# Offset-sampled convolution on one core: statistics read in three pieces, first spreading product split, the second group's masks made on GpSimd

## The chip, the cores and the metric

The program runs on 1 core of one Trainium2 chip. The metric is the device time of one execution in microseconds (us), lower is better. Engines are called as the profile calls them: PE is TensorE (PEld its weight loads), DVE is VectorE, ACT is ScalarE, POOL is GpSimd, SP is SyncE, which here only issues DMAs.

## The reference, cut to what matters

Input `x` is 8 x 32 x 32 x 32 (samples, channels, rows, columns), all f32. Each of the 256 planes is normalised by its own mean and variance, a 3x3 convolution of the normalised input gives two offsets per point, and the normalised plane is sampled bilinearly at the point plus its offsets. The result is added to `x`.

```python
g = _gn(x)                                   # per plane: (x - mean) / sqrt(var + 1e-5)
offs = conv3x3(g, W_off).reshape(B * C, H * W, 2)   # 64 output channels: y and x offset of each plane
cy = clip(offs[..., 0] + gy, 0, H - 1); cx = clip(offs[..., 1] + gx, 0, W - 1)
v_t = v_lt + fy * (v_rt - v_lt)              # four neighbours in g, at floor and ceil of cy, cx
v_b = v_lb + fy * (v_rb - v_lb)
return x + (v_t + fx * (v_b - v_t))
```

## The kernel before

The kernel assumes that all offsets are smaller than 1 in size, so that the four neighbours of a point lie among the nine points around it. It checks that at the end (`overs`, `over1`, `far`) and has a slow branch for the other case, which does not run here.

Three layouts of `x` are loaded. `xs` (128 partitions = 4 samples x 32 channels, two groups of samples g = 0, 1) serves the statistics alone. `xr` has the rows cut for the convolution (one sample has 512 columns), with partition = row phase and channel. `xb` has the points and a border for the sampling. Loads of `xr` and `xb` come in five pieces: samples 0, 1, 2-3, 4-5, 6-7 (`LOADS`). SP issues all loads in one written order (lines 207 to 222), and all DMAs of SP share one queue.

The statistics of group g run on DVE in `stats(g)` (lines 465 to 472): `bn_stats` on each half of `xs`, `bn_aggr`, then mean and variance are readied. POOL raises the variance to the power -1/2 (`power(g)`, line 289, tile `std`). `masked(g)` (lines 474 to 481, on DVE) makes three 128x4 masks RSTD, SHIFT and GAIN; `spread(g)` on PE (lines 648 to 653) multiplies them with constant 0/1 matrices (`spr`), one product for each layout: layout 0 is that of `xr`, layout 1 that of `xb`. Its results are copied from PSUM to `coef` by `coefs` or `all_coefs` on DVE (lines 483 to 490).

After that each sample b goes through a pipeline over four engines, in orders that are written out by hand:

- `normalise(b)` makes `xc` from `xr` and `coef` (DVE line 496 for sample 0, ACT line 357 for the others); `zero_rows(b)` on POOL (line 284) zeroes the two border rows.
- The convolution on PE (line 678): 3 products of 128x512 in f32 for a sample, each recorded as two matmuls.
- `tables(b)` (line 266) and `mixed_table(b)` (line 270), on POOL for samples 1 to 7, build difference tables of the points in `tab`; a shifted copy is made by ACT (line 363) or by a DMA from `tab` to `tab` (line 227).
- `signs(b)` on ACT (line 380) writes the positive parts of the offsets to `pos`. `choose_x(b)` (line 506) and `choose_y(b)` (line 512) on DVE pick table entries by them.
- `take_ox(b)` (line 524) on DVE multiplies by the x offset, POOL adds (`add_vertical`, line 293, for sample 0; `add_vertical_and_both`, line 305), `take_oy(b)` (line 528) multiplies by the y offset, `finish(b)` (line 534) forms the result, and SP stores it.

Each engine executes its list in order, so an instruction that waits holds up all that stand behind it. PE computes sample 0, sample 1, then `spread(1)`, then samples 2 to 7. On POOL the order around the change is `tables(1)`, `zero_rows(1)`, `mixed_table(1)`, `tables(2)`, `power(1)`, `zero_rows(2)`, `mixed_table(2)`, `tables(3)`, `zero_rows(3)`, `mixed_table(3)`, `add_vertical(0)`. On DVE it is `choose_x(0)`, `masked(1)`, `choose_y(0)`, `take_ox(0)`, `all_coefs(1)`, `choose_x(1)`, `choose_y(1)`, `take_oy(0)`, `take_ox(1)`; `take_oy(0)` waits for `add_vertical(0)` of POOL:

```python
def take_oy(b):
    dve.wait_ge(s_adds, b + 1 if b < LAST else B + 1)
    nc.vector.tensor_tensor(msel[:, b], offsets(b, 0), msel[:, b], ALU.mult).then_inc(s_ver, 1)
```

Of the kernel before, what the change touches and what calls it, by code (L numbers as in the profile page):

```python
# [25 lines left out]
ALU = mybir.AluOpType  # L26
# [3 lines left out]
B, C, H, W = 8, 32, 32, 32  # L30
O = 2 * C
TAPS = 3
P = 128
GROUPS, PER_GROUP = 2, P // C
HALF = H * W // 2
# [20 lines left out]
COEF_BANK = (4, 3), (4, 4)  # L56
COEF_READ = (1, 2), (3, 3)
# [11 lines left out]
def sampled_conv(nc, x, x_conv, x_point, w_conv, spread_map, grid, out):  # L69
    ctx = ExitStack()  # L70
    with ctx:  # L71
        def sb(name, shape, dt=F32):
            return ctx.enter_context(nc.sbuf_tensor(name, shape, dt))

        def sem(name):
            return ctx.enter_context(nc.semaphore(name))
# [8 lines left out]
        bn6 = sb("bn6", [P, GROUPS, 2, 6])  # L85
# [49 lines left out]
        s_x = [[sem(f"s_x{g}{h}") for h in range(2)] for g in range(GROUPS)]  # L135
# [56 lines left out]
        def _(sp):  # L192
# [5 lines left out]
            def load_point(i):  # L198
                at = slice(LOADS[i][0], sum(LOADS[i]))
                sp.dma_start(xb[:, at].rearrange("p b r w -> p (b r w)"),  # L200
                             x_point[:, at].rearrange("p b r w -> p (b r w)")).then_inc(s_xb[i], 16)

            def load_half(g, h):
                at = slice(h * HALF, (h + 1) * HALF)
                sp.dma_start(xs[:, g, at], xs_src[:, g, at]).then_inc(s_x[g][h], 16)

            load_half(0, 0)
            load_half(0, 1)
# [3 lines left out]
            load_point(0)  # L212
            load_conv(1)
            load_point(1)
            load_half(1, 0)
            load_half(1, 1)
# [57 lines left out]
        def _(pool):  # L274
# [46 lines left out]
            power(1)  # L321
            zero_rows(2)
# [127 lines left out]
        def _(dve):  # L450
# [13 lines left out]
            def stats(g):  # L464
                for h in range(2):
                    dve.wait_ge(s_x[g][h], 16)
                    done = mark(nc.vector.bn_stats(bn6[:, g, h, :], xs[:, g, h * HALF:(h + 1) * HALF]))  # L467
                dve.wait_ge(s_dve, done)
                nc.vector.bn_aggr(mv[:, g, :], bn6[:, g].rearrange("p h s -> p (h s)")).then_inc(s_mv, 1)
# [13 lines left out]
            def coefs(g, layout):  # L483
                dve.wait_ge(s_spread, 2 * g + layout + 1)
                nc.vector.tensor_copy(coef[:, g, layout].rearrange("p t b -> p (t b)"), coef_ps[g][layout]).then_inc(s_coef, 1)

            def all_coefs(g):
                dve.wait_ge(s_spread, 2 * g + 2)
                nc.vector.tensor_copy(coef[:, g].rearrange("p l t b -> p l (t b)"), ps[:, COEF_BANK[g][0], :, 0:SCALARS])\
                  .then_inc(s_coef, 1)  # L490
# [62 lines left out]
            masked(1)  # L553
            y_chosen = choose_y(0, x_chosen)
            take_ox(0, y_chosen)
            all_coefs(1)
# [90 lines left out]
        def _(pe):  # L647
            def spread(g):
                pe.wait_ge(s_mask, 3 * g + 3)
                pe.wait_ge(s_spr, 16)  # L650
                for layout in range(2):
                    nc.tensor.matmul(coef_ps[g][layout], meet[:, layout, :], mask[:, g].rearrange("p t b -> p (t b)"),  # L652
                                     start=True, stop=True).then_inc(s_spread, 1)
# [91 lines left out]
```

## Time and profile before

| | us |
|---|---|
| time, median of 3 runs (42.86, 43.02, 46.01) | 43.02 |
| time of the profiled execution | 43.15 |
| its span, first to last instruction | 41.4 |
| time around the span (43.15 - 41.4) | 1.75 |
| busy in the span: DVE / PE / ACT / POOL | 33.0 / 30.9 / 27.4 / 25.6 |

All times of the profile count from the start of the span. A row of the timeline gives the start, the duration, the engine, the line, the operation with its output and input, and in brackets the idle time of that engine before it with what ended it. SPq is SP's queue, where a row is the issue of a DMA and not its transfer. One row can stand for several instructions (x2), and instructions of one engine overlap a little, so that a start can lie some hundredths before the end of the row ahead.

### The profile page before, as it was taken

How to read it: one execution, taken by the hardware profiler on the slowest of the kernel's cores; microseconds unless marked ns; L12 is line 12 of the kernel's file. 1: busy time of each engine (PE TensorE's matmuls, PEld its weight loads, DVE VectorE, ACT ScalarE, POOL GpSimd, SP SyncE). 2: the span in 40 equal slices, each digit the busy share in tenths (PEclk: the TensorE clock that was granted, in tenths of full speed). 3: DMA queues.
4: the chain of work that ended last, by engine and by line, in shares of the span. 5: the costliest groups of instructions: out<-in, count | busy, mean ns of one | idle time of the engine just before them, and what ended most of it. 6: DMA issues, size and time to landing. Idle time of an engine off the chain costs nothing.

```text
span 41.4 us, 454 instructions
## 1 busy us (share of the span) xinstructions
PE 30.9 (75%) x74; PEld 11.8 (29%) x74; DVE 33.0 (80%) x69; ACT 27.4 (66%) x55; POOL 25.6 (62%) x39
## 2 busy tenths in 40 slices
PE   0899996989999999999999999999999400000010
PEld 0342413343334363334443144333342000000010
DVE  1406734896949899989999999999989999999810
ACT  2910000037078999979299499799999999589800
POOL 3000050008999799999999999999999128083000
PEclk9999999999999999999999999999999999995555
DMA  0199979999999993021004303000640431201270
GB/s 0 38 347 263 287 181 342 319 390 382 415 362 439 377 431 147 0 85 50 0 0 143 119 0 117 18 0 0 236 161 8 148 114 48 79 0 54 72 249 5
DMA packets 4178, 6.64 MB, mean 161 GB/s; under 512 B 464, under 2 KB 2640, under 8 KB 4176
## 3 DMA queue, kind: packets, MB, share of 16 engines
q1 hardware_dynamic: 4176, 6.62, 45.6%
q14 instruction: 2, 0.02, 0.2%
HBM read 4.88 MB, written 1.05 MB: 143 GB/s over the span
## 4 chain that ended last, share of the span: by engine, by line
PE 31%; DVE 16%; DMA 14%; POOL 12%; issue 11%; ACT 7%; ACTq 3%; SPq 1%; DVEq 0%; POOLq 0%
PE ps L678 29%; DMA xs<-x 8%; DMA tab<-tab 6%; POOL tab L270 4%; ACT wx L404 3%; POOL tab L266 3%; POOL tab L305 3%; DVE tab L506 3%; ACTq L71 2%; DVE res L534 2%; PE ps L652 2%; ACT xc L357 2%; DVE tab L512 2%; DVE bn L467 2%; POOL xc L284 1%
## 5 line engine op out<-in xcount | busy, mean ns | idle before, releaser
L678 PE MATMUL ps<-xc,wt 128*128 128x512 f32 x48 | 23.7, 646 | 0.2 <-DVE xc L500 0.2
L678 PEld LDWEIGHTS ps<-xc,wt 128*128 128x128 f32 x48 | 8.8, 189 | 13.8 <-issue 11.8
L266 POOL TENSOR_TENSOR tab<-xb 128x612 f32<-128x612 f32 x7 | 8.8, 1255 | 3.2 <-DMA xb<-x_point 3.2
L357 ACT ACTIVATE xc<-xr,coef 128x512 f32<-128x512 f32 x7 | 5.6, 811 | 6.8 <-DMA xr<-x_conv 6.7
L506 DVE COPY_PREDICATED tab<-pos,tab 128x768 f32<-128x768 uint32 x8 | 8.8, 1094 | 0.6 <-ACT pos L380 0.5
L305 POOL TENSOR_TENSOR tab<-tab 128x512 f32<-128x512 f32 x6 | 6.6, 1104 | 1.6 <-DVE tab L524 1.6
L404 ACT ACTIVATE wx<-ps,minus_limit 128x512 f32<-128x512 f32 (+1 forms) x8 | 7.1, 898 | 0.6 <-DVE tab L528 0.6
L658 PE MATMUL ps<-warm 128*128 128x512 bf16 x16 | 6.3, 568 | 1.2 <-DVE warm L459 1.2
L380 ACT ACTIVATE pos<-ps 128x512 f32<-128x512 f32 x8 | 4.6, 578 | 3.5 <-PE ps L678 3.5
L512 DVE COPY_PREDICATED tab<-pos,tab 128x512 f32<-128x512 uint32 x8 | 6.2, 776 | 0.1
L270 POOL TENSOR_TENSOR tab<-tab 128x289 f32<-128x289 f32 x7 | 5.6, 806 | 0.2
L524 DVE TENSOR_TENSOR tab<-ps,tab 128x512 f32<-128x512 f32 x8 | 5.5, 684 | 0.0
L686 PE MATMUL base_bank<-ones,over 128*1 128x1 f32 x2 | 0.2, 163 | 6.9 <-DVE over L587 6.9
L467 DVE BATCH_NORM_STATS2 bn<-xs 128x6 f32<-128x512 f32 x4 | 2.7, 694 | 2.4 <-DMA xs<-x 2.4
L289 POOL TENSOR_TENSOR std<-mv,minus_half 128x1 f32<-128x1 f32 x2 | 1.1, 558 | 4.7 <-DVE mv L471 4.7
L371 ACT ACTIVATE base_bank<-xb,coef 128x256 f32<-128x256 f32 x7 | 4.0, 569 | 0.0
L528 DVE TENSOR_TENSOR tab<-ps,tab 128x256 f32<-128x256 f32 x8 | 3.3, 414 | 0.3 <-POOL tab L293 0.3
L658 PEld LDWEIGHTS ps<-warm 128*128 128x128 bf16 x16 | 2.1, 138 | 4.2 <-issue 2.7
L534 DVE SCALAR_TENSOR_TENSOR res<-tab,coef,base_bank 128x256 f32<-128x256 f32 x7 | 3.2, 463 | 0.0
L404 ACT ACTIVATE wx<-off,minus_limit 128x512 f32<-128x512 f32 x4 | 2.8, 711 | 0.0
L686 PEld LDWEIGHTS base_bank<-ones,over 128*1 128x1 f32 x2 | 0.1, 80 | 7.8 <-issue 7.8
L284 POOL TENSOR_TENSOR xc<-xc,spr 128x64 f32<-128x64 f32 x7 | 2.0, 298 | 0.3 <-ACT xc L357 0.3
(37 smaller groups left out, 19.3 us busy)
## 6 DMA issues: line engine op xcount, KB each, us to landing
xr<-x_conv SPq DMA_DIRECT2D x3, 512.0 KB, 7.8
xb<-x_point SPq DMA_DIRECT2D x3, 342.0 KB, 7.1
xs<-x SPq DMA_DIRECT2D x4, 256.0 KB, 4.3
y<-res SPq DMA_DIRECT2D x8, 128.0 KB, 2.0
tab<-tab SPq DMA_DIRECT2D x5, 136.0 KB, 2.1
xr<-x_conv SPq DMA_DIRECT2D x2, 256.0 KB, 4.7
xb<-x_point SPq DMA_DIRECT2D x2, 171.0 KB, 4.9
wt<-w_conv SPq DMA_DIRECT2D x1, 192.0 KB, 4.5
```

The costliest lines, as they stand in the source:

```text
L266: on.tensor_tensor(blocks(b, D, V - D, 2, ROW, R + 2, ROW), there, here, ALU.subtract).then_inc(s_dif[b], 1)
L270: on.tensor_tensor(tab[:, b, M:M + MIXED], tab[:, b, D + ROW:D + ROW + MIXED], tab[:, b, D:D + MIXED], ALU.subtract).then_inc(s_dif[b], 1)
L305: nc.gpsimd.tensor_tensor(onto, onto, added, ALU.add).then_inc(s_adds, 1)
L357: nc.scalar.activation(xc[:, b, :, 1:W + 1], xr[:, b], ACT.Identity, bias=coef[:, g, 0, SHIFT, i:i + 1], scale=coef[:, g, 0, RSTD, i:i + 1 ...
L380: nc.scalar.activation(pos[:, b % POS_BANKS].rearrange("p y n -> p (y n)"), o, ACT.Relu).then_inc(s_pos, 1)
L404: nc.scalar.activation(over[:, side, b:b + n].rearrange("p b n -> p (b n)"), o.rearrange("p b y n -> p (b y n)"), ACT.Relu, bias=minus_lim ...
L506: return mark(nc.vector.copy_predicated(blocks(b, M, TABLE_STEP, 3, ROW), signs(b, 1).to_broadcast([P, 3, R, J]), blocks(b, M + 1, TABLE_S ...
L512: return mark(nc.vector.copy_predicated(blocks(b, M, V + 1 - M, 2, ROW), signs(b, 0).to_broadcast([P, 2, R, J]), blocks(b, M_NEXT, V + 1 + ...
L524: nc.vector.tensor_tensor(both, ox, both, ALU.mult).then_inc(s_prod, 1)
L534: return nc.vector.scalar_tensor_tensor(to, part[:, b], coef[:, g, 1, RSTD, i:i + 1], base_of(b), ALU.mult, ALU.add)
L658: nc.tensor.matmul(ps[:, 0].rearrange("p q n -> p (q n)"), warm[:, 0:P], warm[:], start=True, stop=True)
L678: ins = nc.tensor.matmul(ps[:, b % BANKS].rearrange("p q n -> p (q n)"), wt[:, dx, :], xc[:, b, :, dx:dx + W].rearrange("p r (j q) -> p q ...
```

## The change

Five edits, in one diff:

1. `xs` of group 0 is loaded in three pieces (512, 256 and 256 columns in place of 512 and 512), and the statistics run on three pieces.
2. `spread` waits before each product for the masks that this product needs: layout 0 for RSTD and SHIFT (8 columns), layout 1 for all three (12 columns). `coefs` copies 8 columns for layout 0.
3. `masked(1)` is made by POOL, right behind `power(1)`, as three `tensor_tensor` in place of DVE's fused forms; the second waits for the first, through a semaphore. `masked(0)` stays on DVE.
4. DVE reads group 1's products in two copies instead of one; the second lies in PSUM bank 3 instead of bank 4.
5. The point input of sample 1 (`load_point(1)`) is issued before `load_conv(1)`.

```diff
-HALF = H * W // 2
+PARTS = ((0, 512), (512, 256), (768, 256)), ((0, 512), (512, 512))
-COEF_BANK = (4, 3), (4, 4)
-COEF_READ = (1, 2), (3, 3)
+COEF_BANK = (4, 3), (4, 3)
+COEF_READ = (1, 2), (3, 4)
...
-            load_half(0, 0)
-            load_half(0, 1)
+            load_part(0, 0)
+            load_part(0, 1)
+            load_part(0, 2)
             sp.dma_start(spr[:], spread_map).then_inc(s_spr, 16)
             load_conv(0)
             sp.dma_start(wt[:].rearrange("p t q -> p (t q)"), w_conv).then_inc(s_w, 16)
             load_point(0)
+            load_point(1)
             load_conv(1)
-            load_point(1)
-            load_half(1, 0)
-            load_half(1, 1)
+            load_part(1, 0)
+            load_part(1, 1)
...
+            def masked(g):
+                pool.wait_ge(s_spr, 16)
+                pool.wait_ge(s_mean, g + 1)
+                pool.wait_ge(s_std, g + 1)
+                nc.gpsimd.tensor_tensor(mask[:, g, RSTD], own, std[:, g].to_broadcast([P, PER_GROUP]), ALU.mult)\
+                  .then_inc(s_mask, 1)
+                pool.wait_ge(s_mask, 3 * g + 1)
+                nc.gpsimd.tensor_tensor(mask[:, g, SHIFT], mask[:, g, RSTD], minus_mean[:, g].to_broadcast([P, PER_GROUP]),
+                                        ALU.mult).then_inc(s_mask, 1)
+                nc.gpsimd.tensor_tensor(mask[:, g, GAIN], mask[:, g, RSTD], own, ALU.add).then_inc(s_mask, 1)
...
             tables(2)
             power(1)
+            masked(1)
             zero_rows(2)
...
             def stats(g):
-                for h in range(2):
+                for h, (at, n) in enumerate(PARTS[g]):
                     dve.wait_ge(s_x[g][h], 16)
-                    done = mark(nc.vector.bn_stats(bn6[:, g, h, :], xs[:, g, h * HALF:(h + 1) * HALF]))
+                    done = mark(nc.vector.bn_stats(bn6[:, g, h, :], xs[:, g, at:at + n]))
...
             x_chosen = choose_x(0)
-            masked(1)
             y_chosen = choose_y(0, x_chosen)
             take_ox(0, y_chosen)
-            all_coefs(1)
+            coefs(1, 0)
+            coefs(1, 1)
...
             def spread(g):
-                pe.wait_ge(s_mask, 3 * g + 3)
                 pe.wait_ge(s_spr, 16)
                 for layout in range(2):
-                    nc.tensor.matmul(coef_ps[g][layout], meet[:, layout, :], mask[:, g].rearrange("p t b -> p (t b)"),
+                    pe.wait_ge(s_mask, 3 * g + 2 + layout)
+                    n = SCALARS if layout else 2 * PER_GROUP
+                    nc.tensor.matmul(coef_ps[g][layout][:, 0:n], meet[:, layout, :],
+                                     mask[:, g].rearrange("p t b -> p (t b)")[:, 0:n],
                                      start=True, stop=True).then_inc(s_spread, 1)
```

On POOL, from `mixed_table(1)` to `mixed_table(2)`, before (the order of the engine's list, with the semaphores that each row waits for; line numbers are those of the kernel before):

```order
L270 TENSOR_TENSOR tab<-tab 128x289 [waits s_dif1]
L266 TENSOR_TENSOR tab<-xb 128x2x306 [waits s_xb2]
L289 TENSOR_TENSOR std<-mv,minus_half 128x1 [waits s_mv]
L284 TENSOR_TENSOR xc<-xc,spr 128x2x32 [waits s_norm2,s_spr]
L270 TENSOR_TENSOR tab<-tab 128x289 [waits s_dif2]
```

and in the changed kernel, whose line numbers are a little higher:

```order
L271 TENSOR_TENSOR tab<-tab 128x289 [waits s_dif1]
L267 TENSOR_TENSOR tab<-xb 128x2x306 [waits s_xb2]
L290 TENSOR_TENSOR std<-mv,minus_half 128x1 [waits s_mv]
L296 TENSOR_TENSOR mask<-spr,std 128x4 [waits s_std,s_mean,s_spr]
L299 TENSOR_TENSOR mask<-mask,minus_mean 128x4 [waits s_mask]
L301 TENSOR_TENSOR mask<-mask,spr 128x4
L285 TENSOR_TENSOR xc<-xc,spr 128x2x32 [waits s_norm2,s_spr]
L271 TENSOR_TENSOR tab<-tab 128x289 [waits s_dif2]
```

Three small instructions now stand between `power(1)` and `zero_rows(2)`, and with them all of POOL's later work stands behind them.

On DVE, from `choose_x(0)` to `take_oy(0)`, before:

```order
L506 COPY_PREDICATED tab<-pos,tab 128x3x16x16 [waits s_pos,s_next0]
L478 TENSOR_SCALAR mask<-spr,std 128x4 [waits s_std,s_mean,s_spr]
L479 SCALAR_TENSOR_TENSOR mask<-spr,std,minus_mean 128x4
L481 SCALAR_TENSOR_TENSOR mask<-spr,std 128x4
L512 COPY_PREDICATED tab<-pos,tab 128x2x16x16 [waits s_dve]
L524 TENSOR_TENSOR tab<-ps,tab 128x2x16x16 [waits s_dve]
L489 COPY coef<-ps 128x24 [waits s_spread]
L506 COPY_PREDICATED tab<-pos,tab 128x3x16x16 [waits s_pos,s_next1]
L512 COPY_PREDICATED tab<-pos,tab 128x2x16x16 [waits s_dve]
L528 TENSOR_TENSOR tab<-ps,tab 128x16x16 [waits s_adds]
```

and in the changed kernel:

```order
L516 COPY_PREDICATED tab<-pos,tab 128x3x16x16 [waits s_pos,s_next0]
L522 COPY_PREDICATED tab<-pos,tab 128x2x16x16 [waits s_dve]
L534 TENSOR_TENSOR tab<-ps,tab 128x2x16x16 [waits s_dve]
L499 COPY coef<-ps 128x8 [waits s_spread]
L499 COPY coef<-ps 128x12 [waits s_spread]
L516 COPY_PREDICATED tab<-pos,tab 128x3x16x16 [waits s_pos,s_next1]
L522 COPY_PREDICATED tab<-pos,tab 128x2x16x16 [waits s_dve]
L538 TENSOR_TENSOR tab<-ps,tab 128x16x16 [waits s_adds]
```

The three mask instructions with their wait for POOL are gone from DVE's list, and one copy has become two.

## Rows read from the trace of the kernel before

**Rows 1.** Waits of DVE, 13 to 38.5 us: us in total, times, longest us.

```profile
DVE tab L528 <- POOL tab L293: 0.3, 1, 0.3
```

**Rows 2.** Busy time by engine in a window: PE, PEld, DVE, ACT, POOL, PEclk, DMA share, GB/s.

```profile
17.80:32.20 14.40, 14.33 (x31) 5.27 (x29) 14.14 (x24) 12.65 (x25) 14.24 (x17) 1.00 0.20 67
```

**Rows 3.** Timeline of POOL, 9.4 to 17.8 us: start, duration, instruction, idle before.

```profile
9.42 1.35 POOL L266 TENSOR_TENSOR tab<-xb 128x612 f32<-128x612 f32 x1 [3.23 <-DMA xb<-x_point]
10.72 0.30 POOL L284 TENSOR_TENSOR xc<-xc,spr 128x64 f32<-128x64 f32 x1
...
11.74 1.25 POOL L266 TENSOR_TENSOR tab<-xb 128x612 f32<-128x612 f32 x1
12.94 0.56 POOL L289 TENSOR_TENSOR std<-mv,minus_half 128x1 f32<-128x1 f32 x1
13.80 0.35 POOL L284 TENSOR_TENSOR xc<-xc,spr 128x64 f32<-128x64 f32 x1 [0.30 <-ACT xc L357]
...
17.09 0.64 POOL L293 TENSOR_TENSOR tab<-tab 128x256 f32<-128x256 f32 x1
```

**Rows 4.** DMA issues, one window for each, in order of issue: KB, us from issue to landing.

```profile
xb<-x_point SPq DMA_DIRECT2D x1, 171.0 KB, 5.3
...
xb<-x_point SPq DMA_DIRECT2D x1, 342.0 KB, 6.1
...
xr<-x_conv SPq DMA_DIRECT2D x1, 512.0 KB, 6.9
```

**Rows 5.** Timeline of SP's queue: when these three loads are issued (same order).

```profile
4.03 0.43 SPq L200 DMA_DIRECT2D xb<-x_point  x1
...
5.45 0.43 SPq L200 DMA_DIRECT2D xb<-x_point  x1
5.92 0.60 SPq L195 DMA_DIRECT2D xr<-x_conv  x1
```

**Rows 6.** POOL's groups by shape: busy, mean ns of one.

```profile
L284 POOL TENSOR_TENSOR xc<-xc,spr 128x64 f32<-128x64 f32 x7 | 2.0, 298 | 0.3 <-ACT xc L357 0.3
L293 POOL TENSOR_TENSOR tab<-tab 128x256 f32<-128x256 f32 x2 | 1.3, 640 | 0.0
...
L275 POOL MEMSET minus_half<- 128x1 f32 x1 | 0.1, 99 | 0.3 <-POOLq L734 0.3
```

**Rows 7.** Timeline of POOL: an instruction that waits for the one ahead of it.

```profile
25.89 1.23 POOL L266 TENSOR_TENSOR tab<-xb 128x612 f32<-128x612 f32 x1
27.20 0.82 POOL L270 TENSOR_TENSOR tab<-tab 128x289 f32<-128x289 f32 x1
```

**Rows 8.** Timeline of DVE, 4 to 18 us.

```profile
4.35 0.69 DVE L467 BATCH_NORM_STATS2 bn<-xs 128x6 f32<-128x512 f32 x1 [0.19 <-DMA xs<-x]
...
6.46 0.22 DVE L479 SCALAR_TENSOR_TENSOR mask<-spr,std,minus_mean 128x4 f32<-128x4 f32 x1
6.59 0.22 DVE L481 SCALAR_TENSOR_TENSOR mask<-spr,std 128x4 f32<-128x4 f32 x1
...
13.63 0.23 DVE L478 TENSOR_SCALAR mask<-spr,std 128x4 f32<-128x4 f32 x1 [0.19 <-POOL std L289]
...
15.60 1.09 DVE L506 COPY_PREDICATED tab<-pos,tab 128x768 f32<-128x768 uint32 x1
16.72 0.79 DVE L512 COPY_PREDICATED tab<-pos,tab 128x512 f32<-128x512 uint32 x1
17.77 0.42 DVE L528 TENSOR_TENSOR tab<-ps,tab 128x256 f32<-128x256 f32 x1 [0.26 <-POOL tab L293]
```

**Rows 9.** Timeline of ACT, 12 to 15.2 us.

```profile
12.84 0.82 ACT L357 ACTIVATE xc<-xr,coef 128x512 f32<-128x512 f32 x1
...
14.59 0.58 ACT L380 ACTIVATE pos<-ps 128x512 f32<-128x512 f32 x1
```

**Rows 10.** The DMA stream by window; columns as in rows 2.

```profile
2.00:3.50 1.50, 1.50 (x5) 0.61 (x4) 0.04 (x1) 0.23 (x2) 0.00 (x0) 1.00 0.97 327
3.50:6.00 2.50, 2.50 (x8) 0.76 (x5) 1.77 (x5) 0.00 (x0) 0.38 (x1) 1.00 0.93 237
```

More of the change, by code:

```diff
@@ L84, in sampled_conv @@
         inside = spr[:, 2 * P + PER_GROUP:]
-        bn6 = sb("bn6", [P, GROUPS, 2, 6])
+        bn6 = sb("bn6", [P, GROUPS, 3, 6])
         mv = sb("mv", [P, GROUPS, 2])
@@ L133, in sampled_conv @@
         coef_ps = [[ps[:, COEF_BANK[g][layout], layout, 0:SCALARS] for layout in range(2)] for g in range(GROUPS)]
-        s_x = [[sem(f"s_x{g}{h}") for h in range(2)] for g in range(GROUPS)]
+        s_x = [[sem(f"s_x{g}{h}") for h in range(len(PARTS[g]))] for g in range(GROUPS)]
         s_w = sem("s_w")
@@ L201, in load_point, with load_part @@
                              x_point[:, at].rearrange("p b r w -> p (b r w)")).then_inc(s_xb[i], 16)
-            def load_half(g, h):
-                at = slice(h * HALF, (h + 1) * HALF)
+            def load_part(g, h):
+                at = slice(PARTS[g][h][0], sum(PARTS[g][h]))
                 sp.dma_start(xs[:, g, at], xs_src[:, g, at]).then_inc(s_x[g][h], 16)
-            load_half(0, 0)
-            load_half(0, 1)
+            load_part(0, 0)
+            load_part(0, 1)
+            load_part(0, 2)
             sp.dma_start(spr[:], spread_map).then_inc(s_spr, 16)
@@ L464, in stats @@
             def stats(g):
-                for h in range(2):
+                for h, (at, n) in enumerate(PARTS[g]):
                     dve.wait_ge(s_x[g][h], 16)
-                    done = mark(nc.vector.bn_stats(bn6[:, g, h, :], xs[:, g, h * HALF:(h + 1) * HALF]))
+                    done = mark(nc.vector.bn_stats(bn6[:, g, h, :], xs[:, g, at:at + n]))
                 dve.wait_ge(s_dve, done)
-                nc.vector.bn_aggr(mv[:, g, :], bn6[:, g].rearrange("p h s -> p (h s)")).then_inc(s_mv, 1)
+                nc.vector.bn_aggr(mv[:, g, :], bn6[:, g, 0:len(PARTS[g])].rearrange("p h s -> p (h s)")).then_inc(s_mv, 1)
                 dve.wait_ge(s_mv, 2 * g + 1)
@@ L483, in coefs @@
             def coefs(g, layout):
+                n = SCALARS if layout else 2 * PER_GROUP
                 dve.wait_ge(s_spread, 2 * g + layout + 1)
[L485 to L489, printed above, removed]
+                nc.vector.tensor_copy(coef[:, g, layout].rearrange("p t b -> p (t b)")[:, 0:n], coef_ps[g][layout][:, 0:n])\
                   .then_inc(s_coef, 1)
@@ L648, in spread @@
             def spread(g):
-                pe.wait_ge(s_mask, 3 * g + 3)
                 pe.wait_ge(s_spr, 16)
                 for layout in range(2):
-                    nc.tensor.matmul(coef_ps[g][layout], meet[:, layout, :], mask[:, g].rearrange("p t b -> p (t b)"),
+                    pe.wait_ge(s_mask, 3 * g + 2 + layout)
+                    n = SCALARS if layout else 2 * PER_GROUP
+                    nc.tensor.matmul(coef_ps[g][layout][:, 0:n], meet[:, layout, :],
+                                     mask[:, g].rearrange("p t b -> p (t b)")[:, 0:n],
                                      start=True, stop=True).then_inc(s_spread, 1)
```

## The prediction

> **What bounds the kernel now.** I read the waits first. From 13 us to the end, DVE waits for another compute engine's data only for tenths of a microsecond: the row to see is `take_oy(0)` waiting 0.3 us for POOL's `add_vertical(0)` [rows 1]. Then the busy time by window: from 17.8 to 32.2 us, POOL is busy 14.24 and DVE 14.14 of 14.40 us [rows 2]. So behind `take_oy(0)` two engines run full side by side and feed each other; whatever shifts both at that place shifts the end by as much, since no idle time is left in which to catch up. The reader should take one question from this: at `take_oy(0)`, which of the two is late? The timelines answer it. DVE ends `choose_y(1)` at 16.72 + 0.79 = 17.51 and begins `take_oy(0)` at 17.77, after 0.26 us of idling for POOL [rows 8]. POOL's `add_vertical(0)` ends at 17.09 + 0.64 = 17.73 [rows 3]. So POOL is late, and DVE has 0.26 us in hand.
>
> Followed back, POOL has one gap ahead of that point: 0.30 us before `zero_rows(2)` at 13.80, waiting for ACT's `normalise(2)` [rows 3]. From 13.80 to 17.73 it has none. And `normalise(2)` starts at 12.84 [rows 9], just behind the landing of its input at 5.92 + 6.9 = 12.82 [rows 4, 5]. So the gap is the load's doing. Ahead of it stand `power(1)` at 12.94 and `tables(2)` at 11.74 [rows 3], whose input landed at 5.45 + 6.1 = 11.55 [rows 4, 5].
>
> **The first statistics, two masks, and PE's start.** The second half of `xs` is waited for 0.19 us and then read in 0.69 us [rows 8]. In two pieces, the first is read before the second lands; since two quarters cost a little more than a half, I take 0.07 us of gain (bounds: 0.19 if the last piece lands no later than the half did and reading splits evenly; minus 0.3, below, if it lands later). Waiting for two masks saves the step between the second and the third, 6.59 - 6.46 = 0.13 us [rows 8]. Together PE's first convolution and `signs(0)` come some 0.2 us earlier. This doesn't reach the end: behind `signs(0)` ACT runs into `normalise(2)`, which waits for its load at 12.82 whatever PE does, and from there ACT needs 14.59 + 0.58 - 12.84 = 2.33 us until the signs of sample 1 are there [rows 9]. So `choose_x(1)` can start at 15.2 at best, instead of 15.60 [rows 8].
>
> **The masks taken off DVE.** They begin at 13.63 after 0.19 us of waiting, start 0.13 us apart and take 0.22 each, 0.48 in all [rows 8]; one copy more costs some 0.1 back. Of this gain of some 0.6 us, 0.4 can be used (15.60 to 15.2, the signs above), so DVE is through with `choose_y(1)` at 17.51 - 0.4 = 17.1. But then it stands before `take_oy(0)`, and that waits for POOL. Against POOL's 17.73 it would have 0.6 us in hand, and can use none of it unless POOL is earlier. If that cover went, and DVE set the pace, the 0.6 would count; that is rival D.
>
> **The masks put on POOL.** I build POOL's list again, with d for any delay of the loads.
>
> - `load_point(1)` now goes ahead of `load_conv(1)` with its 256 KB. `tables(1)` (1.35 us [rows 3]) starts earlier by what 256 KB take at 327 GB/s [rows 10], 0.8 us, near 8.6. But `normalise(1)` now gets the later place in the stream, 4.03 + 5.3 = 9.33 [rows 4, 5], as the bytes ahead of it are those that were ahead of `xb`. It starts 0.07 later (9.40 + d), takes 0.82 as `normalise(2)` does, and POOL follows 0.14 behind (12.84 + 0.82 = 13.66 to 13.80 [rows 3, 9]). So `zero_rows(1)` starts at 10.36 + d instead of 10.72.
> - `tables(2)` follows `zero_rows(1)` by 11.74 - 10.72 = 1.02 [rows 3], at 11.38 + d. Its input lands at 11.55 + d, and POOL starts 0.09 behind a landing (9.33 to 9.42 [rows 3]): 11.64 + d. Of the 0.36 us won, 0.10 is left.
> - `power(1)` starts 1.20 later, at 12.84 + d, and ends 0.56 later, at 13.40 + d [rows 3]. Its row shows no idle time ahead of it: the variance is there.
> - Three masks of 128x4. No row shows such an operation on POOL. A 128x64 takes 0.298, a 128x256 0.640 [rows 6]: 1.78 ns for a column, 0.184 without any, so 0.19 for 4 columns. A memset of one column takes 0.10 [rows 6], the power of one column 0.56 [rows 3]; those are the bounds. I take 0.19, from the plain two-input operations that are nearest in kind. RSTD and SHIFT each wait for the instruction ahead, which costs 0.08 (25.89 + 1.23 = 27.12 to 27.20 [rows 7]); back to back the next starts some 0.03 before the end. RSTD 13.48, SHIFT 13.75, GAIN 13.91, `zero_rows(2)` 14.07, all + d. `normalise(2)`, ready at 13.80 + d as before, is no longer what it waits for.
>
> So `zero_rows(2)` moves from 13.80 to 14.07 + d: by 3p - 0.30 + d, with p the price of a mask. Behind it queue `mixed_table(2)`, `tables(3)`, `zero_rows(3)`, `mixed_table(3)` and `add_vertical(0)`, back to back; `add_vertical(0)` ends at 18.00 + d, and `take_oy(0)` moves by + 0.27 + d. PE waits for these rows too, but its conv of sample 2 is reached at about the same time as before.
>
> The rows above speak for the cheap mask. No row so far has a mask on POOL. The Trainium skill, in "GPSIMD Engine Reference", section "Performance versus the Vector engine", says that elementwise work should stay on the Vector engine, as GpSimd takes about twice the time. By that rule a mask would cost 2 x 0.22 = 0.44 us, the shift would be 1.02 + d, and the time some 0.75 us above mine; it is weighed as rival C.
>
> **The loads.** The bytes are the same, so d is at least 0. Against that stand an extra issue on SP, where one follows the other by 5.92 - 5.45 = 0.47 us [rows 5], and shorter rows: from 3.5 to 6 us, when `spr`, `wt` and `xb` with their rows of 1 to 1.5 KB move, the stream makes 237 GB/s, against 327 from 2 to 3.5 us with 2 KB rows [rows 10]. 256 KB at the lower rate take 0.30 us longer. As the queue is some 5 us behind its issues [rows 4], an issue more hardly shows later on; I take d = 0.1, and 0 and 0.47 as bounds.
>
> **The sum.** + 0.27 + 0.1 = + 0.37 us. On the profiled execution's own time (span 41.4 and 1.75 around it, 43.15) this gives 43.52. That execution lies 0.13 above the median of 43.02, so for a median I expect 43.39, say 43.4: + 0.9%, not to be told from no change.
>
> **The rivals.** Times are for the median, 43.02.
>
> - A, the forecast: POOL's chain sets `take_oy(0)`; p from 0.15 to 0.25 and d from 0 to 0.2 give + 0.15 to + 0.65, or 43.2 to 43.7. Chance 0.60.
> - B: the additional piece costs a full slot of SP, d = 0.47, and every load is late by it. + 0.27 + 0.47 = + 0.74, 43.8. For it: `zero_rows(2)` hangs on two landings. Against: the backlog of 5 us. That the third piece then lands too late to help the statistics at all belongs here. Chance 0.12.
> - C, the slower side: masks on POOL are dear. At the price of `power`, p = 0.56, the shift is 1.38 + 0.1 = 1.48 us, 44.5. It decides from p = 0.35, where 3p - 0.30 + 0.1 passes 0.86 us (2%). For it: the only operation of one column on POOL costs 0.56. Against: that is a power, and 128x64 with 16 times the columns of a mask costs 0.30. Chance 0.08.
> - D, the faster side: DVE's saving arrives, since POOL has its data sooner: loads land earlier than byte order says, or `tables(2)` and `zero_rows(2)` are held up less. If POOL's chain keeps ahead, `take_oy(0)` starts when DVE is there, 17.15 + d with d = 0.1, or 0.5 us earlier: 42.5. For it: in 3.5 to 6 us the stream is slow by something that another order may avoid. Against: the loads that landed at 11.55 and 12.82 have the same bytes ahead of them as before. Chance 0.20, of which 0.05 lies beyond 2% (under 42.16), where the loads come so much sooner that ACT's signs move too.
>
> **How the numbers follow.** Two per cent of 43.02 is 0.86 us; that is about what a measurement of this kernel can tell from no change. Faster by more: 0.05, from D's end. Slower by more (over 43.88): C and a quarter of B, 0.11. Within: 0.84. The range reaches from 42.6, which leaves out D's better half, to 43.9, which leaves out C and B's end; A alone gives 43.2 to 43.7.
>
> **What would show it right or wrong.** Right: on POOL, three masks of about 0.19 us behind `power(1)`, no gap before `zero_rows(2)`, and `add_vertical(0)` ending near 18.1; on DVE, `choose_x(1)` near 15.3 and then about 1 us of idling before `take_oy(0)`; PE's first convolution 0.2 us earlier. Wrong: DVE reaching `take_oy(0)` with POOL's result there, masks of 0.35 us or more, or the inputs of samples 2 and 3 landing well before 11.6 and 12.9, or far behind.

## The result, and the profile after

The changed kernel takes 44.17 us (median of 7 runs, 44.14 to 46.25), the kernel before 43.18 on the same chip (7 runs, 42.86 to 46.01). The ratio is 1.0251, 95% interval 1.0193 to 1.0309: slower by 2.5%, some 1.05 us, where 43.4 had been forecast and a range up to 43.9. Ratios, here and below, leave out the runs that lie more than 1.5% above the fastest of their kernel; medians are over all runs.

The profiled execution of the changed kernel took 44.57 us, its span 42.5 and what lies around it 2.07; most other runs have spans of 42.1 or 42.2. The kernel before had 41.4 and 1.75. So about a quarter of the loss lies outside the span (0.32 of the 1.42 us between the two profiled executions), which no term of the sum had.

POOL's timeline after (start, duration, instruction, idle before), which answers to [rows 3]:

```profile
7.91 1.24 POOL L267 TENSOR_TENSOR tab<-xb 128x612 f32<-128x612 f32 x1 [1.37 <-DMA xb<-x_point]
...
13.03 0.55 POOL L290 TENSOR_TENSOR std<-mv,minus_half 128x1 f32<-128x1 f32 x1
13.75 0.20 POOL L296 TENSOR_TENSOR mask<-spr,std 128x4 f32<-128x4 f32 x1 [0.17 <-POOL std L290]
14.03 0.20 POOL L299 TENSOR_TENSOR mask<-mask,minus_mean 128x4 f32<-128x4 f32 x1
14.18 0.20 POOL L301 TENSOR_TENSOR mask<-mask,spr 128x4 f32<-128x4 f32 x1
14.92 0.30 POOL L285 TENSOR_TENSOR xc<-xc,spr 128x64 f32<-128x64 f32 x1 [0.54 <-ACT xc L370]
...
18.16 0.65 POOL L305 TENSOR_TENSOR tab<-tab 128x256 f32<-128x256 f32 x1
```

The masks stand where they were expected, at 0.20 each. But the first one waits 0.17 us behind `power(1)`, and `zero_rows(2)`, at 14.92 instead of 13.80, waits another 0.54 for ACT, which in this execution is late itself. Why it is late, DVE's timeline shows, which answers to [rows 8]:

```profile
4.58 0.78 DVE L480 BATCH_NORM_STATS2 bn<-xs 128x6 f32<-128x256 f32 x2 [0.53 <-DMA xs<-x]
5.40 0.24 DVE L482 BATCH_NORM_AGGREGATE mv<-bn 128x2 f32<-128x18 f32 x1
...
7.85 1.58 DVE L506 TENSOR_SCALAR xc<-xr,coef 128x512 f32<-128x512 f32 x1
9.46 0.23 DVE L510 TENSOR_TENSOR xc<-xc,spr 128x64 f32<-128x64 f32 x1
...
13.67 1.09 DVE L516 COPY_PREDICATED tab<-pos,tab 128x768 f32<-128x768 uint32 x1 [1.01 <-ACT pos L393]
...
18.84 0.42 DVE L538 TENSOR_TENSOR tab<-ps,tab 128x256 f32<-128x256 f32 x1 [0.40 <-POOL tab L305]
```

Two things are to be seen. The statistics are 0.3 us later, not earlier: the two small pieces land so late that they are read back to back from 4.58, and the aggregate begins at 5.40 instead of 5.07. And `normalise(0)` takes 1.58 us, where the same operation took 0.55 before (at 7.57): it began beside POOL's `tables(1)`, which holds from 7.91 to 9.15. PE's first convolution so starts at 9.84 instead of 8.52, `choose_x(0)` on DVE has its signs at 13.67 instead of 12.35, and `normalise(2)` on ACT is reached late.

The stream of loads answers to [rows 10], columns as there:

```profile
2.00:3.50 1.50, 1.50 (x5) 0.61 (x4) 0.14 (x1) 0.23 (x2) 0.00 (x0) 1.00 0.73 175
```

Between 2 and 3.5 us it moves 175 GB/s with the DMA engines busy for 0.73 of the time, where before it was 327 and 0.97. SP's queue at that place:

```profile
0.75 1.34 SPq L205 DMA_DIRECT2D xs<-x  x3
2.13 0.43 SPq L210 DMA_DIRECT2D spr<-spread_map  x1
```

Three issues in 1.34 us put two pieces of 128 KB into the queue that at 327 GB/s last 0.40 us each, less than the 0.47 us from one issue to the next. Early on, the stream is not behind its issues, so it runs dry.

The steady part is unchanged: from 18.9 to 33.3 us POOL is busy as long as from 17.8 to 32.2 before [rows 2].

```profile
18.90:33.30 14.40, 14.40 (x31) 5.40 (x29) 14.09 (x24) 12.66 (x25) 14.24 (x17) 1.00 0.20 67
```

It has moved by about 1.1 us as a whole (`take_oy(0)` from 17.77 to 18.84). The shift arises ahead of `take_oy(0)`, as was argued, and nothing gives it back.

### The profile page after: what moved, and what is told of

It reads as the page before. It is cut to its first block, busy times and chain, and to the rows that moved or that the text cites. A ratio compares the mean times of both kernels' runs of the same rounds, so it can differ in the third digit from the quotient of the medians.

```text
span 42.5 us, 456 instructions
## 1 busy us (share of the span) xinstructions
PE 30.7 (72%) x74; PEld 11.9 (28%) x74; DVE 33.7 (79%) x68; ACT 27.5 (65%) x55; POOL 27.0 (63%) x42
## 3 DMA queue, kind: packets, MB, share of 16 engines
HBM read 4.88 MB, written 1.05 MB: 139 GB/s over the span
## 4 chain that ended last, share of the span: by engine, by line
PE 30%; DVE 18%; DMA 14%; POOL 12%; issue 10%; ACT 7%; ACTq 3%; SPq 1%; DVEq 0%; POOLq 0%
PE ps L690 28%; DMA xs<-x 8%; DMA tab<-tab 6%; DVE xc L506 4%; POOL tab L271 4%; ACT wx L417 3%; POOL tab L267 3%; POOL tab L317 3%; DVE tab L516 2%; ACTq L71 2%; DVE res L544 2%; DVE bn L480 2%; PE ps L663 2%; DVE tab L522 2%; ACT xc L370 2%
## 5 line engine op out<-in xcount | busy, mean ns | idle before, releaser
L480 DVE BATCH_NORM_STATS2 bn<-xs 128x6 f32<-128x512 f32 (+1 forms) x5 | 2.8, 582 | 2.3 <-DMA xs<-x 2.3
L285 POOL TENSOR_TENSOR xc<-xc,spr 128x64 f32<-128x64 f32 x7 | 2.6, 378 | 1.1 <-ACT xc L370 1.1
```

## The experiments

Edits are numbered as in the section on the change.

**1. The order of the loads, and the collision of `normalise(0)` with `tables(1)`.** The first theory was that edit 5 lets `tables(1)` start on top of `normalise(0)`. Two kernels take the collision out of the changed kernel, one puts edit 5 alone into the kernel before, one puts work of the same shape as `tables(1)` there.

`e1_point_after`: the changed kernel with edit 5 undone.

```diff
-            load_point(1)
             load_conv(1)
+            load_point(1)
```

> The changed kernel with edit 5 alone undone: the convolution input of sample 1 is loaded before its point input again. Theory 1 (collision: POOL's tables(1), started early, runs beside DVE's normalise(0) and stretches it from 0.55 to 1.58 us): normalise(0) takes 0.55 us again, PE's first convolution starts near 8.8 instead of 9.84, and the time falls to about 43.6, still above before since the statistics stay late and the masks stay on POOL. Theory 2 (the third piece of the statistics and the later loads are the price, and the order of these two loads hardly matters): PE's start improves by at most 0.3 us, time 43.9 to 44.2. Theory 3 (the masks on POOL are the price): 44.2 as the changed kernel.

`e3_pool_held`: the changed kernel, `tables(1)` held on POOL until `normalise(0)` is through.

```diff
+            pool.wait_ge(s_xc, 1)
             tables(1)
```

> The changed kernel, but POOL's tables(1) waits until DVE is through with normalise(0) and its border rows; loads, pieces and masks as in the changed kernel. Theory 1: normalise(0) takes 0.55 us, PE starts near 8.8, time about 43.6, as in the run with the loads put back. Theory 2: no gain, about 44.2, as the pieces and the loads are as late as they were. Theory 3: about 44.2. If the order of the loads costs by itself, this run stays above the one with the loads put back.

`e2_point_first_alone`: the kernel before with edit 5 only.

```diff
+            load_point(1)
             load_conv(1)
-            load_point(1)
```

> The kernel before with edit 5 alone. Theory 1: if tables(1) starts before or just as normalise(0) does (near 7.6), normalise(0) takes about 1.5 us and the time is about 44.0; if the load lands later than that, by some tenths, normalise(0) keeps its 0.55 us, tables(1) runs behind it, and the time stays near 43.1. The row of normalise(0) and that of tables(1) must go together. Theory 2 and theory 3: 43.1 either way, and normalise(0) 0.55 us.

`e4_dummy_on_pool`: the kernel before with one more subtraction on POOL at that place.

```diff
+            pool.wait_ge(s_spread, 1)
+            nc.gpsimd.tensor_tensor(spare[:], xs[:, 0, 0:612], xs[:, 0, 1:613], ALU.subtract)
```

> The kernel before with one operation more on POOL: a subtraction of 128x612 on spare data, started when the first spreading product is there (near 7.3 us), where POOL idles; nothing depends on it. Theory 1: normalise(0) cannot proceed until the dummy ends near 8.6 and takes about 1.2 to 1.3 us instead of 0.55; PE starts near 9.2 instead of 8.52 and the time rises by about 0.7 us, to 43.8. Theories 2 and 3: the dummy ends before tables(1) starts at 9.42, so nothing changes: normalise(0) 0.55 us, 43.1.

Measured: e1 44.36 us, ratio 1.034 [1.0194, 1.0486]; e3 44.42, 1.0333 [1.022, 1.0445]; e2 43.39, 1.0028 [0.9969, 1.0087]; e4 46.05 (44.58 to 46.92), too scattered for a ratio. In the profiles of e1 and e3 `normalise(0)` is back at 0.55 us and PE starts at 8.71 and 8.60, and yet both kernels are no faster than the changed one. The collision is real, but without it the loss is still there. That theory fell.

Meetings of this kind are not gone in e1 and e3, though. `tables(1)` now meets another operation of DVE, the mixed table of sample 0 (`mixed_table(0)`, 0.46 us at 9.20 before). In e1, and in h4 below, which is among the fastest kernels:

```profile
9.38 1.38 DVE L271 TENSOR_TENSOR tab<-tab 128x289 f32<-128x289 f32 x1
```

```profile
9.12 1.38 DVE L270 TENSOR_TENSOR tab<-tab 128x289 f32<-128x289 f32 x1
```

So not every meeting costs time. One ahead of PE's first convolution may: the profiled executions of the changed kernel (44.57 us) and of e2 (44.05), which have one there, lie 0.40 and 0.66 us above the medians of their kernels. How often that occurs, and what it adds to an average run, isn't shown.

What happens in a meeting is shown by e4 and e2. DVE, then POOL, in e4:

```profile
7.42 1.35 DVE L501 TENSOR_SCALAR xc<-xr,coef 128x512 f32<-128x512 f32 x1
```

```profile
7.28 1.21 POOL L321 TENSOR_TENSOR spare<-xs 128x612 f32<-128x612 f32 x1 [1.25 <-PE ps L657]
```

and DVE, then POOL, in e2, where `tables(1)` came a little later and met the border's small operation instead, 0.23 us before:

```profile
8.15 1.26 DVE L500 TENSOR_TENSOR xc<-xc,spr 128x64 f32<-128x64 f32 x1
```

```profile
8.09 1.24 POOL L266 TENSOR_TENSOR tab<-xb 128x612 f32<-128x612 f32 x1 [2.12 <-DMA xb<-x_point]
```

In each case DVE's instruction ends just behind POOL's: 8.77 against 8.49 in e4, 9.43 against 9.15 in the changed kernel (0.28 both times), 9.41 against 9.33 for the small one. It doesn't end before POOL is through, whichever row begins first (DVE's by 0.06 us in the changed kernel, POOL's by 0.14 in e4). In e4 a second operation of DVE is held beside `tables(1)`, 1.75 us instead of 0.79 at 9.02, and its lowest run lies 0.8 us above the 43.8 expected. The Trainium skill describes this in "SBUF — State Buffer", section "SBUF: two separate sides": the port pair that the two engines share is an exclusive lock for a whole instruction, not a division of bandwidth, for a GpSimd operation that reads SBUF against a DVE operation in a two-port mode or with two SBUF inputs. The trace agrees in these numbers; in which mode `normalise(0)` ran, no row shows.

**2. Each edit alone.**

`e7_masks_on_pool_alone`: the kernel before with edit 3 (`masked(1)` of POOL, as in the change).

```diff
             power(1)
+            masked(1)
...
-            masked(1)
```

> The kernel before with edit 3 alone, the masks of group 1 on POOL. By the masks of 0.20 us found in the changed kernel, zero_rows(2) moves from 13.80 to about 14.3 (power(1) at 12.94, its end plus 0.2, three masks, the start of the next), 0.3 to 0.5 us; theories 1 and 2: time 43.4 to 43.6. Theory 3: 43.9 or more.

`e6_three_pieces_alone`: the kernel before with edit 1.

```diff
+PARTS = ((0, 512), (512, 256), (768, 256)), ((0, 512), (512, 512))
...
+            load_half(0, 2)
```

> The kernel before with edit 1 alone. Theory 2: the last statistics end some 0.25 us later, and all loads land some 0.1 to 0.4 later; time 43.6 to 44. Theory 1: the same 0.25 us pushes DVE's mixed(0) from 9.20 to about 9.4, against the start of tables(1), so mixed(0) should be found at 1.4 us instead of 0.46 in the profile; the time scatters between 43.2 and 44.2, more than that of the kernel before. Theory 3: 43.1.

`e8_split_alone`: the kernel before with edit 2 (and the two copies of edit 4 that go with it).

```diff
...
-                pe.wait_ge(s_mask, 3 * g + 3)
...
+                    pe.wait_ge(s_mask, 3 * g + 2 + layout)
+                    n = SCALARS if layout else 2 * PER_GROUP
```

> The kernel before with edit 2 alone (two waits and 8 columns for layout 0, and group 1's results read by two copies). The first convolution starts 0.13 us earlier, but normalise(2) still waits for its load at 12.8: 43.1 by the chain. By theory 1 DVE's list for sample 0 is through 0.13 us earlier, ahead of tables(1), so fewer executions collide: the scatter is smaller than that of the kernel before, and the median 43.0 to 43.1.

`e5_two_pieces_loads_back`: edits 2, 3 and 4.

```diff
-PARTS = ((0, 512), (512, 256), (768, 256)), ((0, 512), (512, 512))
+PARTS = ((0, 512), (512, 512)), ((0, 512), (512, 512))
...
-            load_point(1)
             load_conv(1)
+            load_point(1)
```

> The changed kernel without edits 1 and 5: two pieces of the statistics, loads in the order of before; the split spreading product and the masks on POOL stay. Theory 1 (collisions of POOL's tables(1) with DVE's operations that use two SBUF reads are the price, and DVE's list for sample 0 has to be through when tables(1) starts): the first convolution starts near 8.4, mixed(0) takes 0.46 us, and what is left is the masks' shift of zero_rows(2) to about 14.1: time 43.4, 0.3 above before. Theory 2 (the third piece and later loads are the price): 43.1 to 43.4 as well. Theory 3 (the masks on POOL are the main price): 43.9 to 44.2.

Measured: the masks alone 44.04 us, ratio 1.0195 [1.0118, 1.0272]; the third piece alone 43.83, 1.0017 [0.9966, 1.0068]; the split alone 42.75, 0.994 [0.9892, 0.9987]; edits 2 to 4 together 43.74, 1.0189 [1.0117, 1.026]. So the masks alone carry most of what was lost, 0.84 us of 43.26, and the split alone is a small gain that the prediction hadn't seen. The third piece shows no cost here, without the split; beside it, it does (the set of four below). Which kernels would have a meeting was guessed wrong twice: `mixed_table(0)` takes 1.43 us in e5, where 0.46 was expected, and 0.46 in e6, where 1.4 was.

**3. What the masks cost: POOL's list, DVE's saving, or something outside the span?** Spans of e7 are 41.5 to 42.1, and around them lie 1.98 to 2.05 us, instead of 1.75 to 1.86.

`f3_masks_twice`: the kernel before, the masks made by DVE as ever and once more by POOL into a tile that nothing reads.

```diff
             power(1)
+            masked_again(1)
```

> The kernel before, DVE's masks left in place, with the three mask operations made on POOL a second time behind power(1), results unused. If POOL's chain is the bound at take_oy(0) and DVE's saving is worth nothing, this is as slow as the kernel with the masks moved (44.0; span 41.5 to 42.1, around 2.0). If DVE's part of the edit counts, it is slower than that by some 0.4 us, as DVE keeps its masks too (44.4).

`f1_longer_pool_list`: the kernel before, POOL's list longer by three memsets with two waits each, at a place where POOL idles.

```diff
+            for k in range(3):
+                pool.wait_ge(s_ones, 1)
+                pool.wait_ge(s_const, 2)
+                nc.gpsimd.memset(spare[:, 4 * k:4 * k + 4], 0.0)
```

> The kernel before with three memsets more on POOL, each behind two waits that are long met, at a place where POOL idles (1 to 5 us); nothing depends on them. In the runs so far the time around the span is 1.75 to 1.86 us where the masks are on DVE and 1.98 to 2.18 us where POOL got instructions. Theory A (a longer list of POOL costs by itself, outside the span): time around the span 2.0 to 2.1, span unchanged near 41.2, time 43.3 to 43.4. Theory B (that difference belongs to the masks or the dummy themselves): around 1.8 as before, time 43.1.

`f2_masks_on_pool_short_list`: e5 with the three memsets of constants moved from POOL to DVE.

```diff
...
-            nc.gpsimd.memset(ones[:], 1.0).then_inc(s_ones, 1)
...
+            nc.vector.memset(ones[:], 1.0).then_inc(s_ones, 1)
```

> The run with split product and masks on POOL (two pieces, loads as before), with three constants of POOL's start made by DVE instead, so that POOL's list is as long as before but for its waits. Theory A: time around the span back to about 1.8, span as in the run it is made from (41.5 to 42.1), time 43.4 to 43.5 instead of 43.74. Theory B: around stays 2.0, time 43.7.

`f5_masks_back_on_dve`: the changed kernel with edit 3 undone.

```diff
             power(1)
-            masked(1)
...
+            masked(1)
```

> The changed kernel with the masks of group 1 back on DVE; three pieces, split product, point input first and two copies stay. Theory A: the masks carry 0.25 us around the span and 0.4 to 0.5 us on POOL's chain, so the time falls to 43.3 to 43.6, around 1.8; what is left over before is the pieces and the loads. Theory B (the collision of tables(1) with normalise(0), which comes from the loads' order and stays here, is the price): about 44.1, normalise(0) near 1.5 us in the profile.

Measured: f3 43.68 us, ratio 1.0156 [1.0094, 1.0218]. Masks made twice cost nearly as much as masks moved (1.0195, intervals overlap), so what DVE saves is worth little or nothing, and POOL's list is the price. DVE's waits in f3 from 13 to 38.5 us show it, beside the 0.3 of [rows 1]:

```profile
DVE tab L542 <- POOL tab L306: 0.7, 1, 0.7
```

f1 43.7 us, 1.0136 [1.0085, 1.0188], with spans of 41.3 to 41.6 (41.1 to 41.6 in the kernel before) and 2.23 to 2.31 us around them. Here the span has hardly grown; some 0.45 us lie outside it. f2 43.68, 1.0123 [1.0068, 1.0178], with 1.89 to 1.98 around: moving as many instructions off POOL's list gives back about 0.1 of the 0.23 us by which e5 lies above the kernel before. One thing goes with it in the traces: a third packet of the instruction queue. In the part of f1's trace behind 41.5 us the queue has

```profile
q14 instruction: 1, 0.01, 0.9%
```

All kernels with instructions added to POOL's list have one at the end, but for f2; the kernel before and those that add nothing to that list have none. Whether this packet costs these tenths isn't shown; f2, without it, has still 0.1 too much. So what lies outside the span goes with POOL's list, and its cause stays open. f5 43.62, 1.0138 [1.0071, 1.0205]: undoing the masks gives back 0.5 us and not all, and 1.78 to 1.86 us lie around its spans.

**4. What else is lost: pieces or order of loads?** With the masks on DVE, two kernels were tried that differ from f5 by one edit each.

`g1_split_point_first`: edits 2, 4 and 5, that is f5 with two pieces.

```diff
-PARTS = ((0, 512), (512, 256), (768, 256)), ((0, 512), (512, 512))
+PARTS = ((0, 512), (512, 512)), ((0, 512), (512, 512))
...
-            load_part(0, 2)
```

> The changed kernel with the masks of group 1 on DVE and with two pieces of the statistics: the split product, the point input first and the two copies are left (edits 2, 4 and 5). Theory P (the third piece carries the rest of the loss): 42.7 to 43.0, as the split alone. Theory L (the order of the loads carries it): 43.4 to 43.7, as with the pieces.

`g2_split_three_pieces`: edits 1, 2 and 4, that is f5 with the loads in the old order.

```diff
-            load_point(1)
             load_conv(1)
+            load_point(1)
```

> The changed kernel with the masks of group 1 on DVE and with the loads in the order of before: the split product, three pieces and the two copies are left (edits 1, 2 and 4). Theory P: 43.4 to 43.7. Theory L: 42.7 to 43.0.

Measured: g1 42.79 us, ratio 0.985 [0.9801, 0.9899]; g2 43.61, 1.0021 [0.9982, 1.0059]. Beside f5's 1.0138 this reads as: the order of the loads does no harm, the third piece does. As these two came from another chip than f5, and the changed kernel with two pieces had not been run, all four combinations of pieces and masks were run on one chip, with edits 2, 4 and 5 in each.

`h1_after_two_pieces` is the changed kernel with the edit of g1, `h2_after_again` the changed kernel, `h3_masks_dve_three` f5 and `h4_masks_dve_two` g1, the last three with no further edit.

> The changed kernel with its first statistics in two pieces again (edit 1 undone, edits 2 to 5 kept). The four kernels of this set are all combinations of two and three pieces with group 1's masks on POOL or on DVE, the other edits being the same, on one chip. Theory P (the third piece carries a part of its own): faster than the changed kernel by 0.4 to 0.8 us, a ratio to the kernel before of 1.000 to 1.015. Theory M (once the masks are on POOL, they set the end, and the number of pieces no longer matters): within 0.2 us of the changed kernel, 1.02 or more.

> The changed kernel itself, as the corner of the set of four: three pieces, masks on POOL. Both theories: 1.02 to 1.03.

> Three pieces, masks on DVE. Theory P: 1.005 to 1.015, well above the version with two pieces. Theory M: as the version with two pieces and masks on DVE, 0.98 to 0.99.

> Two pieces, masks on DVE: only the split of the spreading product and the order of the loads are left of the change. Both theories: 0.98 to 0.99, the fastest of the four. If the effects add up, the version with two pieces and masks on POOL lies above this by as much as the changed kernel lies above the one with three pieces and masks on DVE.

Measured, as ratios to the kernel before (43.35 us there), with the time around the span:

| | masks on DVE | masks on POOL |
|---|---|---|
| two pieces | h4 0.9896 [0.9824, 0.9968], 1.76 to 1.86 | h1 1.0097 [1.005, 1.0144], 1.98 to 2.08 |
| three pieces | h3 1.0039 [0.999, 1.0087], 1.77 to 1.87 | h2 1.0238 [1.0148, 1.0328], 1.99 to 2.07 |

The two effects add up: the third piece costs 1.4% in either column (0.0143 and 0.0141 of 43.35, 0.62 us), the masks on POOL 2.0% in either row (0.0201 and 0.0199, 0.87 us). What is left of the change gains 1.0%, 0.45 us. The sum, 0.62 + 0.87 - 0.45 = 1.04 us, is the whole loss. That it fits so well is luck: each ratio is known to 0.5 to 0.9%, and kernels that were measured twice moved by as much (f5 and h3 are the same kernel, 1.0138 and 1.0039; g1 and h4, 0.985 and 0.9896). Theory P holds and theory M falls.

The set has the split in all four kernels, so it prices the third piece beside the split. With three pieces and the masks on DVE no kernel lies below 1, neither with the split (1.0021 in g2, 1.0039 in h3, 1.0138 in f5) nor without it (1.0017 in e6); with two pieces those with the split do (0.994 in e8, 0.985 in g1, 0.9896 in h4). So the 0.62 us can as well be read, in part, as a gain of the split that the third piece undoes.

The profiles of h4 and h3 show what the third piece does when no mask is on POOL. POOL, ACT, the DMA stream and DVE of h4 (two pieces):

```profile
11.38 1.24 POOL L266 TENSOR_TENSOR tab<-xb 128x612 f32<-128x612 f32 x1
...
13.54 0.29 POOL L284 TENSOR_TENSOR xc<-xc,spr 128x64 f32<-128x64 f32 x1 [0.41 <-ACT xc L357]
```

```profile
12.59 0.81 ACT L357 ACTIVATE xc<-xr,coef 128x512 f32<-128x512 f32 x1
```

```profile
2.00:3.50 1.50, 1.50 (x5) 0.60 (x4) 0.07 (x1) 0.23 (x2) 0.00 (x0) 1.00 0.95 342
```

```profile
17.47 0.42 DVE L525 TENSOR_TENSOR tab<-ps,tab 128x256 f32<-128x256 f32 x1 [0.23 <-POOL tab L293]
```

and the same rows of h3 (three pieces):

```profile
12.03 1.24 POOL L267 TENSOR_TENSOR tab<-xb 128x612 f32<-128x612 f32 x1 [0.19 <-DMA xb<-x_point]
...
14.18 0.30 POOL L285 TENSOR_TENSOR xc<-xc,spr 128x64 f32<-128x64 f32 x1 [0.40 <-ACT xc L358]
```

```profile
13.22 0.81 ACT L358 ACTIVATE xc<-xr,coef 128x512 f32<-128x512 f32 x1 [0.29 <-DMA xr<-x_conv]
```

```profile
2.00:3.50 1.50, 1.50 (x5) 0.60 (x4) 0.00 (x0) 0.23 (x2) 0.00 (x0) 1.00 0.81 279
```

```profile
18.10 0.42 DVE L526 TENSOR_TENSOR tab<-ps,tab 128x256 f32<-128x256 f32 x1 [0.20 <-POOL tab L294]
```

With three pieces both inputs of sample 2 are waited for, `tables(2)` and `zero_rows(2)` are some 0.64 us later, and `take_oy(0)` with them. This pair stands far apart. Over all profiles, `xr` of sample 2 landed at 12.3 to 13.0 us in the twelve with two pieces (median 12.5) and at 12.8 to 13.2 in the eight with three (median 13.0), so the loads account for some 0.4 of the 0.62 us at most. The stream between 2 and 3.5 us moved 298 to 342 GB/s in the one set and 175 to 287 in the other, with no overlap.

In e6 and g2 something else was seen: DVE's last mask meets `mixed_table(2)`, and is held. In g2 on DVE, and on POOL:

```profile
14.14 0.84 DVE L482 SCALAR_TENSOR_TENSOR mask<-spr,std 128x4 f32<-128x4 f32 x1
```

```profile
14.16 0.80 POOL L271 TENSOR_TENSOR tab<-tab 128x289 f32<-128x289 f32 x1
```

That is 0.6 us more for an operation of 0.22, and DVE is then the late engine at `take_oy(0)`. But this isn't the third piece's alone: f1, which has two pieces and its `power(1)` earlier than the kernel before (12.79), has the same row:

```profile
13.86 0.84 DVE L486 SCALAR_TENSOR_TENSOR mask<-spr,std 128x4 f32<-128x4 f32 x1
```

In the changed kernel this can't happen, as that mask is POOL's; there it was `normalise(0)` that was held in the profiled execution. How the 0.62 us divide between the loads and such meetings in an average run stays open: each run has one profile, and in the two profiles of the same kernel `take_oy(0)` starts 0.27 us apart (g1 and h4) or 0.18 (f5 and h3).

For the masks, POOL's timeline of h1 has the price without any wait for ACT:

```profile
12.79 0.55 POOL L289 TENSOR_TENSOR std<-mv,minus_half 128x1 f32<-128x1 f32 x1
13.51 0.20 POOL L295 TENSOR_TENSOR mask<-spr,std 128x4 f32<-128x4 f32 x1 [0.17 <-POOL std L289]
13.79 0.20 POOL L298 TENSOR_TENSOR mask<-mask,minus_mean 128x4 f32<-128x4 f32 x1
13.95 0.20 POOL L300 TENSOR_TENSOR mask<-mask,spr 128x4 f32<-128x4 f32 x1
14.10 0.30 POOL L284 TENSOR_TENSOR xc<-xc,spr 128x64 f32<-128x64 f32 x1
```

From the end of `power(1)`, 13.34, to `zero_rows(2)` are 0.76 us; before it was 0.30 [rows 3]. `zero_rows(2)` itself is later by 0.56 us than in h4 (14.10 against 13.54); e7 and f3 have it 0.55 and 0.44 later than the kernel before.

Behind `take_oy(0)` DVE waits once more, at `choose_x(6)`, for the shifted copy of `tab` that a DMA makes. In the kernel before, then in h1:

```profile
30.72 1.10 DVE L506 COPY_PREDICATED tab<-pos,tab 128x768 f32<-128x768 uint32 x1 [0.19 <-DMA tab<-tab]
```

```profile
31.10 1.10 DVE L515 COPY_PREDICATED tab<-pos,tab 128x768 f32<-128x768 uint32 x1 [0.33 <-DMA tab<-tab]
```

In e7 this wait is 0.39 us, in h4 and g1 there is none. So h1, 0.54 us behind h4 at `take_oy(0)` (18.01 against 17.47), is 0.79 behind at `take_oy(5)` (33.12 against 32.33), and e7 goes from 0.49 behind the kernel before to 0.70. Why the copy is late in these executions isn't shown.

Of the kernels run, h4 (which is g1) beats both the kernel before and the changed one: 0.9896 and 0.985 of the time before, and so does e8 with 0.994.

## Why the prediction was wrong, step by step

**POOL is late at `take_oy(0)`, and DVE's saving can't be used: right.** f3 shows it: masks made twice cost about as much as masks moved. Rival D falls. (Where DVE's last mask is held, in e6, g2 and f1, DVE is the late one.)

**The price of the masks: right in kind, and far too small. This is the step that failed most:** the sum had + 0.27 us, all of it on POOL's chain, and measured are 0.87 in the set of four and 0.84 in e7, where the masks are the only edit (f5 gave a smaller price, 0.5). The mask itself was well judged: 0.19 was taken, and 0.20 is what it takes. The step behind `power(1)` was put at 0.08 and is 0.17, so that from the end of `power(1)` to `zero_rows(2)` the sum had 14.07 - 13.40 = 0.67, and measured are 0.76. Another 0.10 had been taken off because `power(1)` was to come earlier by the new order of the loads; e7 and f3 have the old order. So the rows show 0.44 to 0.56 us at `zero_rows(2)` instead of 0.27. The wait for the copy at `choose_x(6)`, which the prediction left out by looking at waits for compute engines only, adds some 0.2 in e7 and h1. At `take_oy(5)` these single executions are 0.44 (f3), 0.70 (e7) and 0.79 us (h1) late, around the 0.65 by which the spans grow. The Trainium skill's rule for elementwise work on GpSimd ("GPSIMD Engine Reference", section "Performance versus the Vector engine") would have made a mask 0.44, an estimate from twice DVE's 0.22; the trace does not agree for operations this small, 0.20 on POOL against 0.22 on DVE. So rival C falls, though the time came out above its limit of 2%: the masks are dear, but not by the price of an operation.

**What lies around the span: missing.** The sum carried the 1.75 us over unchanged. With the masks on POOL they are 2.04 in h1 and h2, 0.22 more than in h3 and h4. Of the 0.87 us that the masks cost, the span's part is so 0.65, and the other quarter could not be had from any row of the span.

**The third piece: wrong too.** A gain of 0.07 us in the statistics and a delay d of 0.1 in the loads were taken, since "the queue is some 5 us behind its issues". The 5 us were measured from issue to landing for loads issued between 4 and 6 us [rows 4, 5]. At 2 us, where the extra issue stands, the stream ran dry instead. The statistics came 0.3 us later, in the profile after and over all profiles (the bound of -0.3 that was named; the aggregate begins at 5.05 with two pieces and at 5.32 with three, by the medians), and the loads some 0.4 later. Beside the split the piece costs 0.62 us where the sum had 0.1. In the total this hardly shows, and that is luck: the split and the order, left out of the sum, give back 0.45, so that everything but the masks comes to 0.17 us in h3, near the 0.1 of the sum (to 0.59 in f5, the same kernel). Rival B had the mechanism, a slot of SP that delays every load, with 0.47 us and a chance of 0.12; its 43.8 falls short too, as it had the masks at + 0.27 like the forecast.

**The order of the loads: harmless in the end, though not for the reason given.** `tables(1)` starting earlier was costed as a gain on POOL alone. In the profile it met `normalise(0)` on DVE, and cost 1.03 us of DVE's time there. That such meetings can happen was not considered. But e1 and e3 show that without this one the kernel is no faster, and e2 and g1 that the order costs nothing that can be measured in their ratios.

**The split of the spreading product: called without effect, measured 0.6% faster alone,** and with edit 5 1.0 to 1.5%. The argument was that `normalise(2)` waits for its load at 12.82 whatever PE does. That load landed anywhere from 12.3 to 13.0 in kernels with two pieces, and in h4 ACT came to `normalise(2)` at 12.59 straight from the operation ahead of it, with no wait for a load (12.84 in [rows 9]). In e8 and g1 too ACT comes to it without a wait. So a bound that in one profile lies 0.1 us ahead of the next one is no bound. Which row the gain comes through isn't shown: PE's first convolution starts at 8.51 in e8 and 8.52 before. Nor was the other half of edit 4, the move to PSUM bank 3, run by itself; e8 doesn't have it, h4 and g1 do.

Put together, +0.65 (masks, in the span) + 0.22 (outside) + 0.62 (third piece) - 0.45 (split and order) = 1.04 us, against +0.27 + 0.1 = 0.37.

## What to carry to other kernels

Where one engine's list sets the time of a long stretch, a few small instructions moved onto it cost their full time with their waits, and what the other engine saves isn't paid out: test it by doing the work twice. Count what lies around the span as well; no row shows it. A load cut in pieces costs an issue slot for each piece, and at the start of this kernel the stream ran dry by that much: measure the backlog at the place of the cut, not later. Where edits are bundled, run them as a full set on one chip: without the split, the third piece showed no cost (1.0017), beside it, it cost 1.4%. And an operation that is held in one profile need not be the loss: take the meeting out and time the kernel again.

## What was not expected of the hardware

- An operation of DVE that met one of POOL took 1.58 us instead of 0.55, 1.38 instead of 0.46, 1.26 instead of 0.23, or 0.84 instead of 0.22.
- Instructions added to POOL's list where it idles (f1) lengthened the span by 0.1 us at most and added some 0.45 us outside it.
- An instruction of POOL that waited for the power ahead of it started 0.17 us behind its end; behind a subtraction it was 0.08 [rows 7].
